# Issuing the stack loads of a causal attention kernel from ScalarE instead of SyncE

## The diff under test

The helper that issues a stack and the loop that reloads x get the engine as an argument, and the calls inside the attention loop move from SyncE's program to ScalarE's, behind the exponentials of a pair's first step. The wait of SyncE ahead of them, for the exponentials of the step before, goes with them: in ScalarE's program they come later in order than those. The stacks of pairs 0 and 1 are issued by SyncE as before. The shift rows stay with SyncE.

```diff
+        def load_stack(eng, p, loaded, first=0, end=C):
+            b, cols = p % 2, slice(first * CH, end * CH)
+            for h in range(2):
+                rows = slice((2 * p + h) * HD, (2 * p + h + 1) * HD)
+                row = h * HALF_P
+                eng.dma_start(f32(qs[b][row:row + HD, cols]), f32(scratch[0, 0, rows, cols])).then_inc(loaded, 16)
+                eng.dma_start(f32(qs[b][row + HD:row + PROD, cols]), f32(scratch[0, :, rows, cols])).then_inc(loaded, 16)
+                eng.dma_start(f32(ks[b][row:row + 2 * HD, cols]), f32(scratch[1, :, rows, cols])).then_inc(loaded, 16)
+                eng.dma_start(f32(ks[b][row + 2 * HD:row + PROD, cols]), f32(scratch[1, 0, rows, cols])).then_inc(loaded, 16)
+
+        def load_residual(eng):
+            for c in range(C):
+                eng.dma_start(tiles(x_sb, c), tiles(x_v, c)).then_inc(xres_in, 16)
...
@@ SyncE
-                load_stack(0, stack_in[0] if first else first_stack_in, first, end)
-            load_stack(1, stack_in[1])
+                load_stack(sp, 0, stack_in[0] if first else first_stack_in, first, end)
+            load_stack(sp, 1, stack_in[1])
             for s in range(-PROLOGUE, NS + TAIL):
                 if s in shift_at:
                     send_shift(shift_at[s])
-                if 0 < s < NS and step_of[STEPS[s][0]] == s and STEPS[s][0] % C == 0:
-
-                    p = UNITS[STEPS[s][0]][0]
-                    sp.wait_ge(score_read, exp_slot[s - 1] + 2)
-                    if p + 1 < NP:
-                        load_stack(p + 1, stack_in[(p + 1) % 2])
-                    else:
-                        for c in range(C):
-                            sp.dma_start(tiles(x_sb, c), tiles(x_v, c)).then_inc(xres_in, 16)
...
@@ ScalarE
                     exponentials(s, 0)
                     exponentials(s, 1)
+                    p = UNITS[STEPS[s][0]][0]
+                    if p and step_of[p * C] == s:
+                        if p + 1 < NP:
+                            load_stack(act, p + 1, stack_in[(p + 1) % 2])
+                        else:
+                            load_residual(act)
```

More of the change, by code:

```diff
@@ L373, in _ @@
                     store_parts(it * 2 + b)
[L375 to L384, removed]
             def send_shift(u):
```

## The computation

```python
def attn(x, Wq, bq, Wk, bk, Wv, bv, Wo, bo):            # 16 heads of 16
    q, k, v = (proj(Wq, bq), proj(Wk, bk), proj(Wv, bv))
    scores = jnp.einsum('bhqd,bhkd->bhqk', q, k) * scale
    scores = jnp.where(causal[None, None], scores, jnp.float32(-100000.0))
    out = jnp.einsum('bhqk,bhkd->bhqd', _softmax(scores, axis=-1), v)
    return out.transpose(0, 2, 1, 3).reshape(b, s, 256) @ Wo + bo
def ffn(h, W1, b1, W2, b2):
    return jax.nn.relu(h @ W1 + b1) @ W2 + b2
x = x + _layernorm(attn(_layernorm(x), ...))
x = x + _layernorm(ffn(_layernorm(x), ...))
```

## Baseline

| | |
|---|---|
| time, median of 3 | 2100.04 us (2083.95 to 2103.38) |
| time of the profiled execution | 2087.61 us |
| its span | 2085.9 us |
| granted TensorE clock, mean | 0.935 |
| busy: TensorE, VectorE, ScalarE, GpSimd | 88%, 75%, 65%, 15% |
| chain that ended last | TensorE 70%, DMA 12% (`qs<-shift` 11%), VectorE 7%, ScalarE 5%, SyncE's queue 4% |
| L775, score product | 618.4 us busy, 149.4 us idle before it, 134.1 of them until `qs<-shift` |
| SyncE's queue, bytes | 55.19 MB |
| ScalarE's queue, bytes | 3.55 MB |

### Its profile

One profiled execution on the slowest core, in us unless ns is written; L12 is line 12 of the kernel. 1 busy time (PEld: TensorE's weight loads), 2 busy tenths in 40 slices (PEclk: granted clock), 3 DMA queues, 4 the chain that ended last, 5 costly groups with the idle time before them and its releaser, 6 DMA issues.

```text
span 2085.9 us, 41264 instructions
## 1 busy us (share of the span) xinstructions
PE 1829.1 (88%) x16576; PEld 871.2 (42%) x16576; DVE 1563.3 (75%) x1891; ACT 1352.9 (65%) x2702; POOL 311.2 (15%) x631
## 2 busy tenths in 40 slices
PE   6832999979996999899969998999699999979997
PEld 5711333323442333334423333343233333458886
DVE  6541999978785999687859996878599877457764
ACT  3311677868774888587748885877488888734443
POOL 5202100001120000001200000012000000224433
PEclk9955999999997999899979997999799999989999
DMA  6740000100010001000100010002000200000000
GB/s 220 225 110 39 2 1 2 31 32 2 3 39 24 2 2 36 27 2 2 40 23 2 2 37 26 2 2 42 22 2 2 82 2 2 2 1 20 20 20 21
DMA packets 31028, 61.15 MB, mean 29 GB/s; under 512 B 4936, under 2 KB 20680, under 8 KB 29320
## 3 DMA queue, kind: packets, MB, share of 16 engines
q1 hardware_dynamic: 26440, 55.19, 9.1%
q10 hardware_dynamic: 4416, 3.55, 0.6%
HBM read 37.10 MB, written 20.97 MB: 28 GB/s over the span
## 4 chain that ended last, share of the span: by engine, by line
PE 70%; DMA 12%; DVE 7%; ACT 5%; SPq 4%; issue 2%; POOL 0%; DVEq 0%; ACTq 0%
PE ps L848 26%; PE ps L775 21%; DMA qs<-shift 11%; PE ps L795 10%; DVE mx L1050 3%; PE ps L912 3%; PE ps L930 3%; ACT prob L616 3%; PE ps L828 2%; SPq L395 2%; DMA qk_parts<-parts 2%; PE ps L715 1%; PE ps L786 1%; ACT acc_s L622 1%; PE ps L898 1%
## 5 line engine op out<-in xcount | busy, mean ns | idle before, releaser
L1050 DVE TENSOR_REDUCE mx<-ps 128x2 f32<-128x1024 f32 (+3 forms) x1152 | 1287.6, 1135 | 349.4 <-PE ps L795 218.5
L616 ACT ACTIVATE prob<-ps 128x512 f32<-128x512 f32 (+3 forms) x2304 | 1168.5, 561 | 479.3 <-PE ps L775 452.9
L775 PE MATMUL ps<-qs,ks 50*128 50x512 f32 (+3 forms) x2304 | 618.4, 485 | 149.4 <-DMA qs<-shift 134.1
L848 PE MATMUL ps<-prob,vh 128*17 128x256 f32 x8704 | 693.7, 385 | 12.4 <-ACT acc_s L622 12.2
L795 PE MATMUL ps<-ks,qs 48*128 48x512 f32 (+3 forms) x2304 | 502.6, 399 | 37.8 <-DVE parts L1006 30.5
L775 PEld LDWEIGHTS ps<-qs,ks 50*128 50x128 f32 x2304 | 251.1, 187 | 656.7 <-ACT prob L616 456.1
L848 PEld LDWEIGHTS ps<-prob,vh 128*17 128x17 f32 x8704 | 144.9, 95 | 324.2 <-ACT prob L616 163.3
L795 PEld LDWEIGHTS ps<-ks,qs 48*128 48x128 f32 x2304 | 246.5, 193 | 53.1 <-issue 30.9
L504 POOL TENSOR_SCALAR_AFFINE_SELECT prob<-prob 128x256 f32<-128x256 f32 x256 | 104.4, 408 | 559.5 <-ACT prob L616 558.5
L532 POOL TENSOR_TENSOR h_lo<-h_raw,h_hi 128x512 fp32r<-128x512 f32 x64 | 91.8, 1444 | 131.0 <-ACT h_hi L665 129.4
L511 POOL TENSOR_TENSOR attn_sb<-osum,rden 128x128 f32<-128x128 f32 x64 | 25.8, 403 | 479.9 <-DVE rden L1072 479.9
(11 more groups left out here) (97 smaller groups left out, 1097.9 us busy)
## 6 DMA issues: line engine op xcount, KB each, us to landing
qk_parts<-parts SPq DMA_DIRECT2D x32, 512.0 KB, 4.3
qs<-qk_parts SPq DMA_DIRECT2D x14, 512.0 KB
ks<-qk_parts SPq DMA_DIRECT2D x14, 512.0 KB
x<-in_L_attn_x SPq DMA_DIRECT2D x8, 512.0 KB, 5.9
qs<-shift SPq DMA_DIRECT2D x256, 2.0 KB
x_sb<-in_L_attn_x SPq DMA_DIRECT2D x8, 512.0 KB, 7.6
out_dram<-y SPq DMA_DIRECT2D x8, 512.0 KB, 2.9
qs<-qk_parts SPq DMA_DIRECT2D x14, 256.0 KB
```

What stands on the lines that cost most here:

```text
L616: nc.scalar.activation(prob[:, s // 2 % QUADS_IN_RING, h, s % 2, col:CH], bank(EXP_BANK + n % EXP_BANKS)[:, col:CH], ACT.Exp).then_inc(sco ...
L775: mm(bank(EXP_BANK + n % EXP_BANKS)[:, col:CH], ks[p % 2][row:row + AUG, j * P:(j + 1) * P], qs[p % 2][row:row + AUG, c * CH + col:(c + 1) ...
L848: last = mm(bank(ACC_BANK)[group:group + HD + 1, first:end], vh[:, 2 * jq + k, 2 * p + h, :], prob[:, q % QUADS_IN_RING, h, k, first:end], ...
L1050: v.tensor_reduce(mx[:, u % 2, :, t, b], ps[:, at:at + 2, 0:cols], axis=AX.X, op=ALU.max).then_inc(ring_read, 1)
```

## Expected

TensorE was taken to set the pace, with ScalarE keeping a little slack. From 2100 us, less 100 for shift-row waits and low clock, plus 34 for ScalarE's issuing, came 2034 us; predicted 2035, range 1995 to 2085.

## On the chip

The changed kernel takes 2026.91 us, the median of three runs (2022.17 to 2033.13), against 2100.04 us. The profiled execution took 2026.91 us with a span of 2025.2 us, 60.7 us less than the profiled one of before.

The account below looks back on a forecast made before the run.

Parts of the forecast that it names:

- a gain of 100 us: At pairs' second units: nearly all of 85 us of TensorE standing still plus about 15 us of lower clock comes back.
- a price of 34 us: In ScalarE's program: issuing stacks and x stops exponentials, so TensorE waits, 6 x 4.5 + 7 = 34 us.
- the waits hung on the order of issue: Shift rows queue behind the stack in SyncE's queue; TensorE stands still 18.2 us (even pairs) or 10.2 (odd), 85 us.
- two queues still share the engines but let the rows through in time: Shift rows beside a stack: DMA engines shared, but some 20 us or 6 us pass before TensorE needs the rows.
- The rival named in the prediction: DMA engines work off large stack pieces first, rows stay late, ScalarE's pauses add: 2134 us; slower by over 1%: 0.07.
- the low clock behind the waits was worth 15 us: After waits for shift rows TensorE works at lower clock: some 5 us per even pair, less in odd, about 15 us.
- the pause of ScalarE: While ScalarE issues, no exponential runs; TensorE waits 3.5 to 4.5 us per stack and 6.5 for x, 34 us in all.
- The dip of the clock: After TensorE's waits caused by ScalarE's issuing: perhaps a short dip of the clock, given no size of its own.

## Afterwards

### Why the prediction was right, and where its terms were off

The prediction said 2035 us, range 1995 to 2085, and faster by over 1% with 0.83; 2026.91 us was measured. Its argument was a gain of 100 us, from shift rows no longer standing behind the stack's transfers, less a price of 34 us for ScalarE's issuing. Both terms were sized too low, by 13 and 12 us, and they made up for each other: that the sum came out within 8 us is in part luck.

The main cause. The kernel became faster because the four small shift rows that TensorE needs before a pair's second unit no longer stood, in SyncE's queue, behind the stack of the next pair. TensorE's waits for them after the first pair fell from 86.6 to 5.1 us, and the low clock after each of the long waits went with them. What made that queue slow was the stack's shape: four of its eight transfers, 2 of its 3 MB, have a source whose outer dimension is two, and for 40 us the DMA share was 0.13, two engines of 16. With only these transfers split in 16-row pieces, and everything still in SyncE's one queue, the waits after the first one fell to 1.9 us and the kernel took 2007.29 us, a ratio of 0.9529 (0.9453 to 0.9605), no slower than with the change (0.9674, 0.9586 to 0.9761). The Trainium skill, "DMA: Bandwidth & Descriptors", section "Why a DMA increments its semaphore by 16 and not by 1", says that the number of engines of a transfer is the largest up to 16 that divides the slowest dimension longer than one of both access patterns; the share of 0.13 before the split and of 1.04 after it agree.

Point by point:

- That the waits hung on the order of issue: right. The forecast of 85 us of waiting saved met 81.5 us.
- That two queues still share the engines but let the rows through in time: right, narrowly. Beside a stack in transfer the rows took 7.50 us in an odd pair (16.09 before, 1.63 alone), and TensorE waited 1.0 to 1.15 us there, at a clock that stayed at 1.00. With the eight transfers of a stack issued from ScalarE one every fourth step they took 9.09 us, and TensorE waited 2.7 us and fell to the lower clock. The Trainium skill, same page, section "Issuing engines are not separate DMA queues", has transfers of all issuing engines run on the same 16 engines and interleave; these times agree with it. The rival named in the prediction, large pieces served first whichever queue they are in, 2134 us, did not come.
- That the low clock behind the waits was worth 15 us: too low. Pairs 1 to 7 took 1425.8 us before and 1312.4 us in a kernel free of both waits and pauses (transfers split and spread), 113.4 us less, of which 84.8 were waiting for shift rows (86.6 less 1.8). The other 28.6 us are put down to the clock. The prediction counted 10 us at the lower clock in an even pair and less in an odd one; the eight value products took 1.05 instead of 0.63 us until about 665 us after the wait that ended at 651, and until about 877 us after the shorter one that ended at 862. It was some 15 us behind five of the six waits and 4 us behind the one in pair 1, 78 us in all. With a step of 2.14 us instead of 1.24 that makes an estimate of 33 us, near the 28.6.
- That the pause of ScalarE costs 3.5 to 4.5 us for a stack and 6.5 to 7 for x, 34 us in all: too low in the sum, by two errors that partly cancel. The waiting was sized too high: 3.50, 2.86 and 2.88 us in odd pairs, 1.87 to 1.92 in even ones, 6.2 for x. The dip of the clock, named as perhaps short, was left without a term of its own. TensorE came back at the lower clock every time, for 8 to 10 us after a stack. Against pairs free of waits, an odd pair lost 7 to 8 us, an even one 4 to 5 and the last one 9.6 us: 1358.6 less 1312.4, 46.2 us. Of these 19.3 are TensorE's longer waits for exponentials (33.3 against 14.0 us), 3.3 those for shift rows, and the remaining 23.6 are put down to the low clock. With the stack's transfers split in twelve and issued from ScalarE, the kernel took 2036.29 us with them in a block and 1980.56 us with one every second step, ratios 0.9663 and 0.9438, or 47 us.

Put together, 113.4 less 46.2 is 67.2 us, the drop of the sum of pairs 1 to 7, against a forecast of 100 less 34, 66 us. The change took the small rows out of the slow queue at the price of an engine that TensorE depends on. Splitting the transfers and spreading their issues gets the 113 us without the price (110 with SyncE), from either engine (1980.56 us with ScalarE and 1984.49 us with SyncE).

### What to carry to other kernels

When a small transfer with a deadline lands late, look at what stands ahead of it in its queue and at the DMA share meanwhile: a share of 2 in 16 for 40 us is a matter of the shape of the access pattern, and moving the big transfer to another queue only goes round it. A block of issues on an engine in the steady loop is an interruption of that engine, here for 0.3 to 0.65 us for each transfer of a stack and about 1 us for each of x; put them one by one where it has slack, or on an engine that has none of the loop's work. Price any standing of TensorE by its length plus the low clock behind it: here 2 to 3.5 us of waiting for an exponential cost 4 to 8 us per pair in all.

### What the runs showed of the hardware

- In the changed kernel the clock fell from 1.00 to 0.50 of full speed (2.4 to 1.2 GHz) after waits of 1.87 to 6.2 us in a TensorE that was busy before and behind, and came back 8 to 10 us after their end; waits of 0.97 to 1.15 us for shift rows left it at 1.00. In the kernel with split transfers in SyncE's queue it fell after an idle time of 1.13 us and after a wait of 0.78 us too. Behind the long waits of the kernel before it came back 15 us after their end, 4 us in one case, and 24 us behind one wait of 2.7 us in the kernel with a stack transfer every fourth step.
- Twelve transfers of 256 KB in a burst from SyncE went with three idle times of TensorE of 1.1 to 3.4 us that have no releaser in the trace, 7.5 us in all; the same burst from ScalarE left 0.2 us of that kind, and spread over 24 steps the transfers left none. Transfers of instructions were 23 to 26 us apart across each of SyncE's bursts instead of mostly 10 to 16, and each idle time ended 1.4 to 1.8 us after such a late one; that it is the cause is not shown.
- Issuing takes about the same time on either engine: eight for a stack 4.5 us (5.1 once on ScalarE), eight for x 7.4 us on SyncE and about 7.8 us on ScalarE.
